# An attention phase of eight batches: three loop trips of two batches, or all batches written out

## The edit

The loop is replaced by a Python loop that writes batches 1 to 6 out, so every engine's stream for the attention is straight, and every count that was worked out from the loop's register becomes a constant. The same work is done in the same order, with the same buffers and parities. The loops of the feed-forward phase are kept.

```diff
-            def run_all(engine, run):
-
+            def run_all(run):
                 run(0, FIRST, 0)
-                with engine.Fori(0, BATCH // 2 - 1) as pair:
-                    run(2 * pair + 1, MIDDLE, 1)
-                    run(2 * pair + 2, MIDDLE, 0)
+                for i in range(1, BATCH - 1):
+                    run(i, MIDDLE, i % 2)
                 run(BATCH - 1, LAST, 1)
                 run(BATCH, DRAIN, 0)
...
-                run_all(pe, run)
+                run_all(run)
```

More of the change, by code:

```diff
@@ L1153, in run @@
                                 store_max(sp, units, unit % 2, half)
-                run_all(sp, run)
+                run_all(run)
             @block.tensor
@@ L1296, in _ @@
                 act.wait_ge(const, CONST)
-                run_all(act, run)
+                run_all(run)
             @block.vector
@@ L1414, in run @@
                             scale_rows(dve, feed, 0, 1, feed.work, feed.xin[:, 0], feed.normed)
-                run_all(dve, run)
+                run_all(run)
             @block.gpsimd
@@ L1442, in _ @@
                 pool.memset(lift[:, :], LIFT).then_inc(const, 1)
-                run_all(pool, run)
+                run_all(run)
 def ffn_phase(nc, x1, weights, units, feed, out):
```

## What the kernel has to compute

```python
def _L0_attn_ref(h, Wqvk, Wo):                      # h: (8, 1024, 512), 16 heads of 32
    qvk = (h @ Wqvk).reshape(b, s, 3, H, HD)
    q, v, k = (qvk[:, :, 0], qvk[:, :, 1], qvk[:, :, 2])
    scores = jnp.einsum('bshi,bthi->bsth', q, k) + mask[None, :, :, None]   # causal
    weights = jax.nn.softmax(scores / math.sqrt(d), axis=2)
    wv = jnp.einsum('bsth,bthi->bshi', weights, v).reshape(b, s, d)
    return wv @ Wo

x = x + _layernorm(_L0_attn_ref(_layernorm(x), Wqvk, Wo))
x = x + _layernorm(_L0_ffn_ref(_layernorm(x), ...))  # 512 -> 2048 -> 512, sine activation
```

## Baseline

| | before |
|---|---|
| median of 3 runs | 3336.05 us (3333.89 to 3338.84) |
| the profiled execution: its own time | 3334.82 us |
| the profiled execution: span, first to last instruction | 3332.8 us |
| PE (TensorE matmul) busy | 3150.9 us, 95% |
| DVE (VectorE) busy | 2327.5 us, 70% |
| ACT (ScalarE) busy | 2063.6 us, 62% |
| POOL (GpSimd) busy | 1280.2 us, 38% |
| attention on PE | 586.4 to 1960.0 us of the span |
| PE busy from 758 to 930 us (batches 1 and 2) | 159.92 of 172 us |
| ACT and POOL busy in that stretch | 154.75 and 151.99 of 172 us |
| granted TensorE clock in that stretch | 1.00 |
| PE busy from 1960 to 3332 us (feed-forward) | 1358.80 of 1372 us |
| bytes fetched as instructions | 3.54 MB and 0.86 MB, on two queues |

### One profiled run, no edit

How to read it: one execution, slowest core, us unless ns; L and a number is a source line. 1 busy time by engine, 2 the same in 40 slices (tenths; PEclk the granted TensorE clock), 3 DMA queues, 4 the chain that set the end, 5 groups by cost and what they waited for, 6 DMA issues and landing times. The chain is left out here.

```text
span 3332.8 us, 77773 instructions
## 1 busy us (share of the span) xinstructions
PE 3150.9 (95%) x30020; PEld 1830.6 (55%) x30020; DVE 2327.5 (70%) x4793; ACT 2063.6 (62%) x2451; POOL 1280.2 (38%) x574
## 2 busy tenths in 40 slices
PE   6999998899998999999999879999999999999998
PEld 3444444676766676667676634444444444444443
DVE  5665555688887888888888666666666666666665
ACT  2323332998988898989898935555555555555553
POOL 1000000898989898989898910000000000000000
PEclk9999999999999999999999989999999999999999
DMA  4564753123222222222222230000000000000000
GB/s 140 190 206 139 259 189 112 53 60 85 73 85 74 77 79 78 77 75 78 79 75 81 89 127 6 21 26 26 25 25 25 25 25 25 25 25 25 26 26 26
DMA packets 194113, 246.65 MB, mean 74 GB/s; under 512 B 16960, under 2 KB 135936, under 8 KB 191616
## 3 DMA queue, kind: packets, MB, share of 16 engines
q1 hardware_dynamic: 193792, 242.25, 23.2%
HBM read 148.87 MB, written 92.80 MB: 73 GB/s over the span
## 5 line engine op out<-in xcount | busy, mean ns | idle before, releaser
L1426 POOL TENSOR_TENSOR a_prob_lo<-a_prob,a_prob_hi 128x2048 f16<-128x2048 f32 (+2 forms) x448 | 1191.7, 2694 | 148.9 <-ACT a_prob_hi L1285 147.8
L313 DVE TENSOR_REDUCE u_mx<-a_pw 128x4 f32<-128x512 f32 (+1 forms) x1178 | 728.4, 656 | 192.2 <-PE a_pw L299 127.5
L1275 ACT ACTIVATE a_prob<-a_pst,a_lift,w_exp_scale 128x1024 f32<-128x1024 f32 (+1 forms) x640 | 707.4, 1123 | 131.7 <-PE a_pst L1212 90.7
L1285 ACT ACTIVATE a_prob_hi<-a_prob 128x2048 f16<-128x2048 f32 (+2 forms) x448 | 584.0, 1304 | 0.0
L1731 ACT ACTIVATE f_hidden_work<-f_ph,w_turn,w_fold 128x512 f32<-128x512 f32 x256 | 199.4, 779 | 586.5 <-PE f_ph L1777 586.0
L1777 PE MATMUL f_ph<-f_xT,f_w 128*128 128x512 f16 x2304 | 528.6, 379 | 0.0
L1798 PE MATMUL f_py<-f_w,f_act 128*128 128x512 f16 x2280 | 523.1, 379 | 0.1
L1212 PE MATMUL a_pst<-u_qp,u_kp 98*128 98x256 f16 (+1 forms) x2560 | 464.3, 263 | 36.8 <-ACT a_prob L1275 16.6
L228 POOL TENSOR_TENSOR s_ve<-s_mv,s_eps 128x4 f32<-128x4 f32 x31 | 8.9, 286 | 1273.0 <-DVE s_mv L214 1273.0
L1239 PEld LDWEIGHTS a_acc<-u_vt,a_prob_hi 128*128 128x128 f16 x9216 | 422.6, 96 | 128.7 <-POOL a_prob_lo L1426 38.2
L1239 PE MATMUL a_acc<-u_vt,a_prob_hi 128*128 128x33 f16 x9216 | 448.6, 178 | 43.2 <-POOL a_prob_lo L1426 34.4
(11 more groups left out here) (187 smaller groups left out, 4089.4 us busy)
## 6 DMA issues: line engine op xcount, KB each, us to landing
qk_parts<-q_stage SPq DMA_DIRECT2D x128, 256.0 KB, 3.3
u_qp<-qk_parts SPq DMA_DIRECT2D x192, 128.0 KB, 2.6
u_kp<-qk_parts SPq DMA_DIRECT2D x192, 128.0 KB, 2.7
v_parts<-q_vstage SPq DMA_DIRECT2D x16, 1056.0 KB, 5.3
u_vt<-v_parts SPq DMA_DIRECT2D x32, 528.0 KB, 4.3
q_x<-in_L_attn_h_dram SPq DMA_DIRECT2D x16, 1024.0 KB, 10.2
q_raw<-in_L_ffn_W_dram SPq DMA_DIRECT2D x16, 1024.0 KB, 8.1
u_xr<-in_L_attn_h_dram SPq DMA_DIRECT2D x64, 256.0 KB, 3.0
```

What stands on the lines that cost most here:

```text
L313: dve.tensor_reduce(out, src[:, 0:n * len(heads)].rearrange("p (h n) -> p h n", n=n), AX_X, ALU.max).then_inc(units.released, 1)
L1275: act.activation(prob[:, k % PR, :, off:QC], pst[:, k % 2, :, off:QC], ACT.Exp, scale=exp_scale, bias=lift[:, :]).then_inc(exp_done, 1)
L1285: act.activation(prob_hi[:, first % HR:first % HR + steps, :, off:QC], prob[:, first % PR:first % PR + steps, :, off:QC], ACT.Copy).then_i ...
L1426: pool.tensor_tensor(prob_lo[:, first % HR:first % HR + steps, :, off:QC], prob[:, first % PR:first % PR + steps, :, off:QC], prob_hi[:, f ...
```

## Measured

Change in run time: -0.19%.

The kernel with all eight batches written out takes 3329.69 us (median of 15 runs, 3327.96 to 3332.46), against 3335.94 us for the kernel before in the same runs (15 runs, 3332.74 to 3338.84). That is 6.25 us less; the ratio is 0.9981 with a 95% interval of 0.9973 to 0.9989. The profiled execution took 3329.71 us, with a span of 3327.9 us.

The account below looks back on a forecast made before the run. Between 739 and 1754 us TensorE, ScalarE and GpSimd, near nine tenths busy, wait for each other in turn, without slack for stops of several microseconds. 3336.05 - 8.3 (jumps) - 1.7 (register sums) = 3326.0 us, range 3322.5 to 3330.0 us.

Parts of the forecast that it names:

- two jumps worth 8.3 us: Attention loop, batches 1 to 6: two taken jumps back to the loop's head go, 2 x 4.14 us, all on the path.
- Whose stop it was: At the attention loop's jump: TensorE's taken branch stops about 4.24 us, with ScalarE and VectorE standing behind it.
- The register sums in front of the waits: Attention loop: 1623 sums of 32 ns on TensorE's stream go; at most 2.2 us over 24 units, taken as 1.7 us.
- nothing is added: Whole kernel: the change adds nothing to the work, and the same instructions have to be brought in; no time added.
- The way to the other side: Longer stream brings stops, or feed-forward loop's five jumps stop too: 21.2 us more, about 3347 us; chance of over 0.2% slower 0.05.

Follow-up runs that it names:

- the run meant to keep the sums and drop the jumps: Against the kernel before, the loop over batches 1 to 6 became three loops of one trip each, on all engines; 3328.92 us, ratio 0.998.

## Looking back

### Why the prediction was right, and what it had wrong

The forecast was 3326.0 us and the kernel took 3329.69 us, inside the range of 3322.5 to 3330.0 us but only 0.3 us below its upper end. The gain is 0.19%, so it came out in the band of within 0.2%, to which the prediction gave a chance of 0.08, and not in the one above 0.2%, to which it gave 0.87.

**The main cause of the gain is that the attention's loop no longer jumps back.** In the loop kernel each of the two taken jumps held the work up by about 4.2 us: TensorE's branch took 4.24 us when taken and 83 ns when not, and written out, the work gained 4.17 and 4.28 us at those two places. This step of the prediction, two jumps worth 8.3 us and all of it on the path, was right: 8.45 us came off there.

**Whose stop it was, was wrong.** The prediction had one stop at a jump, TensorE's, with VectorE and ScalarE standing behind it. With TensorE's stream alone written out the kernel took 3337.0 us against 3335.3 us of the loop kernel, and with every stream but TensorE's written out 3334.3 us: no gain clear of the noise either way. At the jumps themselves 0.4 to 1.7 us of 4.2 us came back. VectorE stops on its own behind its own jump: with TensorE's stream straight it stood idle there for 2.8 and 3.8 us, waiting for nothing. The two stops lie over each other, so each hides most of the other; with both of these streams written out, and the three others left in the loop, the kernel took 3328.5 us, the whole gain. The change removed both at once, so the sum didn't suffer.

**Why a jump costs that much here.** In the six microseconds around the first jump, 1074 to 1080 us, the loop kernel's trace shows two packets of 16 KB and five of 8 KB on the instruction queues:

```profile
q14 instruction: 5, 0.04, 2.9%
q8 instruction: 2, 0.03, 2.0%
```

Written out, the same place (1073 to 1079 us) has one of 16 KB and none of 8 KB. Queue 8 is TensorE's: its packets fell from 216 to 205 when TensorE's stream alone was written out, and stayed at 216 when the other four were. The feed-forward part's loop is taken back five times at about 0.2 us on TensorE, and between 2320 and 3080 us no instruction packet moves at all (source view of that loop, kernel before):

```profile
L1823 PEldq COMPARE_BRANCH  x6: 76/208/244, 2294.7 to 3141.1; - x6
```

So its body, of 169 us and 1,650 TensorE instructions, isn't fetched again, and the attention's, of 335 us and 11,282 (two for each of 5,264 matmuls, and 754 others), is. On VectorE the two bodies have 258 and 1,277 instructions. No run changed the length of a body, so the fetch as the reason for the stop is read from these traces and not shown by an experiment. The Trainium skill, "Runtime: NRT & Kernel Launch", section "Instruction fetch mechanics", says that instructions come in blocks of 16 KiB, 256 of them, and that a taken branch out of the two blocks at hand has to wait for the target's. The trace agrees on the block of TensorE's queue, with 3.54 MB in 216 packets, 16.4 KB each. It differs in two places, and there the measurement decides: the other instruction queue moves 8.2 KB a packet (0.86 MB in 105), and TensorE's jump back over 1,650 instructions, more than six blocks, took 0.2 us and moved no packet.

**The register sums in front of the waits, put at 1.7 us, were worth at most 1.4 us.** Straight stretches gained 0.41 us in seven units, 0.06 us a unit, or 1.4 us for 24. It is a bound, since 0.18 us of the 0.41 came right behind a wait for row maxima that the loop kernel alone had there. This is a reading of the two traces and no experiment: in the run meant to keep the sums and drop the jumps, they had been folded into constants. That 52 us of them on TensorE's stream cost so little, since the stream runs ahead of the matmuls, was right.

**The step that failed is "nothing is added".** The forecast was 10.0 us less, measured were 6.25 us. In the one pair of traces the kernel after was 9.6 us ahead by 1680 us (0.7 us of it from before the attention) and 4.9 us at the end. The instructions fetched are fewer, but they come at other moments, and a block of 16 KB can hold up data. Of the 128 transfers of row maxima in the trace after, nine in ten of the 67 with no instruction packet beside them landed within 1.76 us; the 50 with one of 16 KB took 2.1 us in the median and up to 3.6 us. One of these, issued at 833.9 us, landed after 3.0 us, and TensorE waits 0.95 us behind it. Another fetch falls into the last load of rows in the feed-forward part, which lands after 8.7 us instead of 7.4 us and holds TensorE for 1.07 us (1.56 us in a second trace). When TensorE's stream was shifted by 120 instructions, that load had no fetch inside, landed after 7.3 us and the wait was gone. Not every such fetch costs time: a load near 2243 us has one inside in five traces and lands after 7.1 to 7.3 us, as none of its data is left when the fetch ends.

The loop kernel had such waits too, 6.8 us in all for row maxima against 4.6 us after; so in the attention it is their places that changed more than their sum, and the feed-forward part is where the change was the worse for it. Up to its last group of 24 output matmuls that part took 1355.9 and 1355.4 us in the two traces in which TensorE keeps its loop, and 1357.0 to 1358.0 us in the five in which TensorE takes no jump in the attention and its stream isn't shifted. With the shift it took 1356.6 us. The last group itself goes by the clock and not by the change: in two traces of the kernel after it took 8.23 us at a mean granted clock of 0.64 and 7.03 us at 0.76, in the one before 7.03 us at 0.76, and with TensorE's and VectorE's streams written out 5.34 us at 1.00. TensorE had stood idle for 3.3 us ahead of it each time. So of the 3.0 us by which the feed-forward part was longer in the first pair, 1.2 us are the clock in that group, 1.07 us the last load, and 0.52 us a late load near 2510 us that a second trace doesn't have. How much of the shortfall in the median is due to fetches was not measured by itself: single runs of the kernel after lie between 3328.0 and 3332.5 us.

**The way to the other side** named in the prediction, new stops in the longer stream or in the feed-forward loop, didn't come: the trace after the change has no new idle time of that size that waits for nothing, and the feed-forward loop's branches take 76 to 233 ns as before (76 to 244 ns).

### What to carry to other kernels

A hardware loop whose body wasn't fetched again jumped back in 0.2 us here, and one whose body was cost 4.2 us a jump, so count the taken jumps and look whether the instruction queues move during the loop before writing it out. Idle time marked as waiting for nothing, on two engines at once behind a jump, can be two stops and not a stop and its follower: check whether the second one's input was already there, since taking one away gave back only 0.4 to 1.7 us of the 4.2 us. And a change of the stream's length moves every later instruction fetch, so a part that wasn't touched can gain or lose 1 to 2 us by where the blocks fall against its transfers.

### What the runs showed of the hardware

- A taken jump to code that has to be fetched stopped TensorE's sequencer for 3.8 to 4.25 us and VectorE for 2.7 to 3.8 us; ScalarE's and GpSimd's, at the same loop, cost nothing that reached the end.
- A load of 1024 KB landed after 8.6 to 9.2 us where a packet of 16 KB of instructions fell inside and four to seven of its own packets started only when that had ended (six loads). Where the fetch fell inside but none of them was left behind it, the load landed after 7.1 to 7.3 us (five loads), and the last load without any fetch after 7.3 to 7.4 us (three traces).
- The last 24 matmuls took 5.34 us at a granted clock of 1.00, 7.03 us at 0.76 and 8.23 us at 0.64, in traces whose code is the same there; TensorE had been idle for 3.3 us before it each time.
- 120 increments of a semaphore in a row on TensorE took 18.5 us, 154 ns each, though the profile records 51 ns for one.
